# A two-layer vision tower: the embedding in two token halves, attention weights split by columns, one-pass spreads and merges

## The diff under test

Three things are done. First, the embedding's input is laid out so that the first token half with the weights comes in six transfers and the second half in two more behind them; TensorE makes the first half's sums, and then the second half's, with the first half's mean and variance among them; the second half's mean and variance stand among the value products. Second, the query, key and value weights are split into high and low parts by halves of their columns instead of halves of their rows, ScalarE makes each half in a step of its own, and the shares of VectorE and GpSimd and their places in the order change with it. Third, the spreads and all merges of whole 128-row tiles (and the last one of 80 rows) are written as transposes with an identity matrix instead of float32 products; the one tile that straddles the halves keeps its product.

```diff
-        FB = D + NP * B
+        FB = D + NPC
 
         def wlin_s(k):
             return vreg[:, k * FB:k * FB + D]
 
-        def patch_s(k):
-            return vreg[:, k * FB + D:(k + 1) * FB]
+        def patch_s(k, c):
+            o = k * FB + D if c == 0 else KF * FB + k * NPC
+            return vreg[:, o:o + NPC]
+
+        def patch_at(k, c):
+            return slice((k * C + c) * NPC, (k * C + c + 1) * NPC)
...
+        PART = [(2, 0, NC - 2 * P, 2 * P), (2, NC - 2 * P, P, 0)]
+        WHOLE = [[(0, 0), (1, P)], [(3, 3 * P - NC), (4, 4 * P - NC)]]
...
+        def columns(a, p, h):
+
+            return pat(a[:], p * W1 + h * (INNER // 2), [INNER, KD], [1, INNER // 2])
...
+            if (L, c) == (0, 1):
+                return bank(7, NC)
...
+            for i in range(C):
+                r = slice(KF * FB + i * KF // C * NPC, KF * FB + (i + 1) * KF // C * NPC)
+                sp.dma_start(vreg[:, r], blocks[:, r]).then_inc(d_late[i], 16)
+            sp.dma_start(cb[:, 0:CB_ID], const[:, 0:CB_ID]).then_inc(s["d_bias_in"], 16)
+            sp.dma_start(tb[0:BUCKETS, :], table).then_inc(s["d_bias_in"], 16)
...
-                r = slice(p * W1 + W1 // 2, (p + 1) * W1)
-                pool.wait_ge(w_hi[p], 2 if p == 2 else 1)
-                if p == 0:
-                    pool.wait_ge(s["ln_lo"], 1)
-                g.tensor_tensor(wl[:, r], ws[:, r], wh[:, r].bitcast(F32), ALU.subtract).then_inc(s["up_lo"], 1)
+                h = 0 if p == 2 else 1
+                pool.wait_ge(w_hi[p], 2)
+                g.tensor_tensor(columns(wl, p, h), columns(ws, p, h), columns(wh, p, h).bitcast(F32),
+                                ALU.subtract).then_inc(s["up_lo"], 1)
...
+            def columns_high(p, h):
+                act.wait_ge(d_w[p], 16)
+                a.activation(columns(wh, p, h), columns(ws, p, h), ACT.Copy).then_inc(w_hi[p], 1)
+
             for k in range(FULL, KF):
                 act.wait_ge(d_patch[k], 16)
-                for o, x, n in ((wh, wlin_s(k), D), (patch_h, patch_s(k), B * NP)):
-                    a.activation(o[:, k * n:(k + 1) * n], x, ACT.Copy).then_inc(s["tok_hi"], 1)
-            act.wait_ge(d_w[2], 16)
-            for k in range(KD):
-                r = slice(2 * W1 + k * INNER, 2 * W1 + (k + 1) * INNER)
-                a.activation(wh[:, r], ws[:, r], ACT.Copy).then_inc(w_hi[2], 1)
-            act.wait_ge(d_w[1], 16)
-            w_high(1, W1)
+                a.activation(wh[:, k * D:(k + 1) * D], wlin_s(k), ACT.Copy).then_inc(s["tok_hi"], 1)
+                a.activation(patch_h[:, patch_at(k, 0)], patch_s(k, 0), ACT.Copy).then_inc(s["tok_hi"], 1)
+            for k in range(FULL, KF):
+                act.wait_ge(d_late[k // (KF // C)], 16)
+                a.activation(patch_h[:, patch_at(k, 1)], patch_s(k, 1), ACT.Copy).then_inc(s["tok_hi"], 1)
...
-            def norm(L):
-                square(L, 0)
-                square(L, 1)
-                root(L, 0)
-                root(L, 1)
-                high(L, 0)
-                act.wait_ge(d_w[0], 16)
-                act.wait_ge(s["tok_mm"], 4)
-                w_high(0, W1)
-                high(L, 1)
...
+            square(0, 0)
+            columns_high(2, 1)
+            root(0, 0)
+            columns_high(2, 0)
+            high(0, 0)
+            columns_high(1, 0)
+            act.wait_ge(s["tok_mm"], 4)
+            columns_high(0, 0)
+            v_evac(0)
+            columns_high(1, 1)
+            square(0, 1)
+            columns_high(0, 1)
+            v_evac(1)
+            root(0, 1)
+            high(0, 1)
+            v_evac(2)
...
+            def columns_low(p, h, ready):
+                dve.wait_ge(w_hi[p], ready)
+                sub(columns(wl, p, h), columns(ws, p, h), columns(wh, p, h)).then_inc(w_lo[p], 1)
+
+            def patch_low(k, c, split):
+                dve.wait_ge(s["tok_hi"], split)
+                sub(patch_l[:, patch_at(k, c)], patch_s(k, c), patch_h[:, patch_at(k, c)]).then_inc(s["tok_lo"], 1)
...
+            SPLIT0 = 2 * (KF - FULL)
             for k in range(FULL, KF):
-                for j, (o, x, h, n) in enumerate(((wl, wlin_s(k), wh, D), (patch_l, patch_s(k), patch_h, B * NP))):
-                    r = slice(k * n, (k + 1) * n)
-                    dve.wait_ge(s["tok_hi"], 2 * (k - FULL) + j + 1)
-                    sub(o[:, r], x, h[:, r]).then_inc(s["tok_lo"], 1)
+                r = slice(k * D, (k + 1) * D)
+                dve.wait_ge(s["tok_hi"], 2 * (k - FULL) + 1)
+                sub(wl[:, r], wlin_s(k), wh[:, r]).then_inc(s["tok_lo"], 1)
+                patch_low(k, 0, 2 * (k - FULL) + 2)
+            patch_low(FULL, 1, SPLIT0 + 1)
+            patch_low(FULL + 1, 1, SPLIT0 + 2)
...
+            def embedded(i):
+                m, c = MC[i]
...
-            def norm(L):
-                centre(L, 0)
-                centre(L, 1)
-                dve.wait_ge(s["bias_mm"], 1)
-                v.tensor_copy(bias_t, bank(5, REL)[0:HEADS, :]).then_inc(s["bias_ev"], 1)
-                dve.wait_ge(w_hi[2], 1)
-                w_low(2, INNER)
-                normal(L, 0)
-                low(L, 0)
-                normal(L, 1)
...
+            embedded(0)
+            embedded(1)
+            patch_low(FULL + 2, 1, SPLIT0 + 3)
+            patch_low(FULL + 3, 1, SPLIT0 + 4)
+            centre(0, 0)
+            columns_low(2, 1, 1)
+            dve.wait_ge(s["bias_mm"], 1)
+            v.tensor_copy(bias_t, bank(5, REL)[0:HEADS, :]).then_inc(s["bias_ev"], 1)
+            normal(0, 0)
+            embedded(2)
+            embedded(3)
+            low(0, 0)
+            columns_low(1, 0, 1)
+            centre(0, 1)
+            columns_low(0, 0, 1)
             v_evac(0)
+            normal(0, 1)
+            v_evac(1)
             low(0, 1)
-            v_evac(1)
-            dve.wait_ge(w_hi[1], 1)
-            w_low(1, W1 // 2)
-            dve.wait_ge(w_hi[0], 1)
-            w_low(0, W1 // 2)
...
-            for k in range(FULL):
-                pe.wait_ge(d_patch[k], 16)
-                for i, (m, c) in enumerate(MC):
-                    mm(bank(4 + i, NPC), wlin_s(k)[:, m * P:(m + 1) * P], patch_s(k)[:, c * NPC:(c + 1) * NPC],
-                       start=(k == 0), stop=False)
-            for k in range(FULL, KF):
-                pe.wait_ge(s["tok_lo"], 2 * (k - FULL) + 2)
-                for i, (m, c) in enumerate(MC):
-                    w_ = slice(k * D + m * P, k * D + (m + 1) * P)
-                    x_ = slice(k * NP * B + c * NPC, k * NP * B + (c + 1) * NPC)
-                    w = three(bank(4 + i, NPC), wh[:, w_], wl[:, w_], patch_h[:, x_], patch_l[:, x_],
-                              False, k == KF - 1)
-                    if k == KF - 1:
-                        w.then_inc(s["tok_mm"], 1)
...
+            def embed(k, c):
+                for m in range(KD):
+                    o = bank(4 + KD * c + m, NPC)
+                    if k < FULL:
+                        mm(o, wlin_s(k)[:, m * P:(m + 1) * P], patch_s(k, c), start=(k == 0), stop=False)
+                    else:
+                        w_ = slice(k * D + m * P, k * D + (m + 1) * P)
+                        w = three(o, wh[:, w_], wl[:, w_], patch_h[:, patch_at(k, c)], patch_l[:, patch_at(k, c)],
+                                  False, k == KF - 1)
+                        if k == KF - 1:
+                            w.then_inc(s["tok_mm"], 1)
+
+            for k in range(KF):
+                if k < FULL:
+                    pe.wait_ge(d_patch[k], 16)
+                else:
+                    pe.wait_ge(s["tok_lo"], 2 * (k - FULL) + 2)
+                embed(k, 0)
+            pe.wait_ge(d_late[0], 16)
+            embed(0, 1)
             pe.wait_ge(s["const_set"], 3)
             pe.wait_ge(s["cls_set"], 1)
             mean(0, 0)
-            mean(0, 1)
-            pe.wait_ge(s["d_oh"], 16)
-            pe.wait_ge(s["d_table"], 16)
-            mm(ps[0:HEADS, 5, 0:REL], tb[0:BUCKETS, :], cb[0:BUCKETS, CB_OH:CB_OH + REL],
-               start=True, stop=True).then_inc(s["bias_mm"], 1)
-            variance(0, 0)
-            variance(0, 1)
+            embed(1, 1)
+            for k in range(FULL, KF):
+                pe.wait_ge(s["tok_lo"], 2 * (KF - FULL) + k - FULL + 1)
+                embed(k, 1)
+                if k == FULL:
+                    variance(0, 0)
+                    pe.wait_ge(s["d_bias_in"], 32)
+                    mm(ps[0:HEADS, 5, 0:REL], tb[0:BUCKETS, :], cb[0:BUCKETS, CB_OH:CB_OH + REL],
+                       start=True, stop=True).then_inc(s["bias_mm"], 1)
...
             value_full(0, 0)
+            mean(0, 1)
             pe.wait_ge(w_lo[2], 1)
+            pe.wait_ge(s["ln_lo"], 1)
+            value(0, 1)
             pe.wait_ge(s["up_lo"], 1)
-            pe.wait_ge(s["ln_lo"], 1)
-            for g in range(VG):
-                for n in range(2):
-                    if g + n > 0:
```

(71 more changed lines are left out.)

## The program it belongs to

```python
# embedding: K = 768 features of a patch, six slices of 128
x = x.reshape(b, C, HP, P, WP, P).transpose(0, 2, 4, 1, 3, 5).reshape(b, N, F)
h = concat([cls, einsum('bnf,df->bnd', x, W_lin) + b_lin], axis=1) + position_embeddings
# attention, 16 heads of 64
n = layernorm(h)
q, k, v = shape(n @ w_q), shape(n @ w_k), shape(n @ w_v)
attn = softmax(einsum('bhqd,bhkd->bhqk', q, k) + position_bias)
h = h + einsum('bhqk,bhkd->bhqd', attn, v) @ w_o
# experts: the two best of seven by the router, and a shared one
h = h + sum_over_experts(combine * swiglu(layernorm(h))) + shared_swiglu(layernorm(h))
```

## The kernel as it stood

| | |
|---|---|
| median of 3 runs | 318.24 us (318.24 to 318.69) |
| the profiled execution | 319.41 us, span 317.0 us |
| TensorE products busy | 306.0 us, 97% of the span |
| VectorE / ScalarE / GpSimd busy | 190.7 / 186.8 / 155.8 us |
| granted TensorE clock | 1.0 on the mean over the span |
| DMA | 46.03 MB, 145 GB/s on the mean |

### Its profile

How to read it: one execution, slowest core, us unless ns; L and a number is a source line. 1 busy time by engine, 2 the same in 40 slices (tenths; PEclk the granted TensorE clock), 3 DMA queues, 4 the chain that set the end, 5 groups by cost and what they waited for, 6 DMA issues and landing times.

```text
span 317.0 us, 7412 instructions
## 1 busy us (share of the span) xinstructions
PE 306.0 (97%) x3112; PEld 281.4 (89%) x3112; DVE 190.7 (60%) x360; ACT 186.8 (59%) x315; POOL 155.8 (49%) x141
## 2 busy tenths in 40 slices
PE   8989999799999999999999999999999999999895
PEld 7946878699998999999999999999999999976673
DVE  0677135465654696856837775655747586646862
ACT  2683434656545686457597666657475554468561
POOL 6053013664442325465958595867686876000223
PEclk9999999999999999999999999999999999999999
DMA  7956426924000621549584838384858552000002
GB/s 268 407 119 169 96 74 196 284 110 136 2 4 2 198 69 67 179 117 327 179 264 135 276 113 294 104 279 139 270 160 264 163 167 79 11 4 0 0 0 81
DMA packets 32149, 46.03 MB, mean 145 GB/s; under 512 B 4240, under 2 KB 19696, under 8 KB 32112
## 3 DMA queue, kind: packets, MB, share of 16 engines
q1 hardware_dynamic: 29712, 41.71, 41.9%
q0 software_dynamic: 960, 2.43, 2.3%
q10 hardware_dynamic: 1440, 1.38, 1.5%
HBM read 38.22 MB, written 5.71 MB: 139 GB/s over the span
## 4 chain that ended last, share of the span: by engine, by line
PE 81%; DVE 6%; POOL 5%; ACT 3%; issue 3%; DMA 1%; DVEq 0%; POOLq 0%; ACTq 0%
PE ps L1528 20%; PE ps L1530 19%; PE ps L1529 19%; PE ps L1868 6%; PE ps L1700 3%; PE ps L1671 3%; PE ps L1565 2%; PE ps L1558 2%; DVE w_lo L990 2%; POOL w_lo L488 2%; POOL v_region L545 2%; PE ps L1543 1%; DMA v_region<-expert_out,row_i 1%; PE ps L1536 1%; PE ps L1656 1%
## 5 line engine op out<-in xcount | busy, mean ns | idle before, releaser
L1528 PE MATMUL ps<-c_region,w_hi 128*128 128x224 f32 (+2 forms) x304 | 87.7, 289 | 0.0
L1530 PE MATMUL ps<-c_region,w_lo 128*128 128x224 f32 (+2 forms) x304 | 85.3, 280 | 0.0
L1529 PE MATMUL ps<-c_region,w_hi 128*128 128x224 f32 (+2 forms) x304 | 85.3, 280 | 0.0
L481 POOL TENSOR_TENSOR w_lo<-w_stage,w_hi 128x512 fp32r<-128x512 f32 x30 | 48.3, 1628 | 29.8 <-ACT w_hi L719 29.7
L1528 PEld LDWEIGHTS ps<-c_region,w_hi 128*128 128x128 f32 x304 | 58.1, 191 | 0.6 <-DVE c_region L990 0.3
L1529 PEld LDWEIGHTS ps<-c_region,w_hi 128*128 128x128 f32 x304 | 58.1, 191 | 0.2
L1530 PEld LDWEIGHTS ps<-c_region,w_lo 128*128 128x128 f32 x304 | 58.0, 191 | 0.0
L719 ACT ACTIVATE w_hi<-w_stage 128x1024 fp32r<-128x1024 f32 (+1 forms) x42 | 49.7, 1196 | 2.6 <-DVE v_region L1374 2.6
L990 DVE TENSOR_TENSOR c_region<-s_region,c_region 128x448 fp32r<-128x448 f32 (+1 forms) x44 | 37.2, 847 | 17.4 <-ACT c_region L846 12.3
L488 POOL TENSOR_TENSOR w_lo<-w_stage,w_hi 128x512 fp32r<-128x512 f32 x28 | 38.0, 1386 | 8.3 <-ACT w_hi L719 8.3
L1528 PE MATMUL ps<-xn_hi,w_hi 128*128 128x296 f32 x128 | 40.0, 313 | 0.6 <-DVE w_lo L990 0.6
(11 more groups left out here) (186 smaller groups left out, 603.3 us busy)
## 6 DMA issues: line engine op xcount, KB each, us to landing
w_stage<-in_w_gate SPq DMA_DIRECT2D x17, 512.0 KB, 5.1
w_stage<-in_w_up SPq DMA_DIRECT2D x17, 512.0 KB, 4.8
w_stage<-in_w_down SPq DMA_DIRECT2D x8, 1024.0 KB, 5.5
v_region<-in_blocks SPq DMA_DIRECT2D x6, 416.0 KB, 5.6
expert_rows<-zeros SPq DMA_DIRECT2D x1, 1792.0 KB, 9.5
v_region<-expert_rows SPq DMA_DIRECT2D x1, 1344.0 KB, 8.0
expert_out<-v_region ACTq DMA_DIRECT2D x6, 224.0 KB, 3.8
w_stage<-in_w_v SPq DMA_DIRECT2D x1, 1024.0 KB, 7.9
```

Source lines behind the costliest of these rows:

```text
L481: w = g.tensor_tensor(wl[:, r], ws[:, r], wh[:, r].bitcast(F32), ALU.subtract)
L1528: mm(o, a_h, b_h, start=start, stop=False)
L1529: mm(o, a_h, b_l, start=False, stop=False)
L1530: return mm(o, a_l, b_h, start=False, stop=stop)
```

## A guess before measuring

The prediction took TensorE to set the pace at the front and GpSimd's fetches to bound the chain ahead of the merge. It summed 318.24 - 1.4 (front) - 0.5 (merges) = 316.3 us, range 314.9 to 317.7.

## Measured

Run time stayed within half a per cent, down by 0.37%.

The changed kernel takes 317.51 us (median of 20 runs, 316.42 to 319.55); the kernel before, in 20 runs beside it, 318.68 us. The ratio is 0.9963, 95% interval [0.9949, 0.9977]: faster by 0.23 to 0.51%, about 1.2 us. The forecast was a gain of 1.9 us.

A forecast was written before the change was run, and what follows sets the result against it.

The forecast's parts named there:

- The direction: Whole kernel: it gets faster, chance 0.80; within 0.2% 0.12, slower 0.08.
- the old waits: Front, TensorE: gaps of 0.45 us for the squares and 0.98 us for the normalised values get other products over them.
- the front's size: Front, up to the first projection: 1.4 us saved of TensorE's 2.05 us of named gaps.
- the new waits that the prediction expected: Front: some new waits open, as VectorE and ScalarE serve more steps in a fixed order; no separate size given.
- the way to the other side: Front, VectorE: second-half splits precede first-half sums; transfers some 3 us late delay the first mean, giving 319.5 us; slower 0.08.
- the same work, only earlier or by columns: Front, weight splits: their work stays the same, only moved earlier or cut by columns; no cost of their own was given.
- The shift reaches the end: Front to end: TensorE goes straight on into projections and scores, so the front's 1.4 us reaches the end.
- The spreads' saving is lost ahead of the fetches: Near the end: two spreads save 10 records, about 1.1 us, all lost because TensorE would only wait longer for GpSimd's fetches.
- The merges give 0.5 us: Near the end: merges save 8 records, about 0.8 us, mostly on the path, so 0.5 us counts.

## Review

### Why the prediction was wrong in its sizes

Three terms are used here. The front is everything up to the first of the query and key products, the first projection; a split makes the low part of an operand; and near the end a spread copies slot numbers and weights over the partitions, and a merge adds the rows that GpSimd fetched into the sums.

The forecast was a gain of 1.9 us, 1.4 from the front and 0.5 from the merges, with nothing from the spreads. The kernel got faster by about 1.2 us (0.9963 [0.9949, 0.9977]). The direction held, and the old waits closed as argued; the sizes did not hold.

**The step that failed is the front's size: that of TensorE's 2.05 us of gaps 1.4 would be saved.** This left 0.65 us for what stays and for the new waits that the prediction expected. The old waits for the squares and the normalised values did vanish. But the new order opened or kept two others, 1.07 us ahead of the first mean and 0.72 us ahead of the first projection, so the named idle time went from 2.05 to 1.79 us only: 0.26 us saved. With the front alone the kernel took 317.77 us, ratio 0.9975 [0.9959, 0.9991]; added to the new spreads and merges it moved the ratio from 0.9974 to 0.9963. So the front gave some 0.35 to 0.8 us, and in the traces the first projection came only 0.17 us sooner on the mean of two profiles each (31.68 and 31.31 before, 31.23 and 31.43 after).

**Main cause of the shortfall: VectorE became the engine that the front waits for, twice.** Each was shown by an edit of its own.

- VectorE took a split of the second half's patches ahead of the first half's embedding sums, and that split waited for the second late transfer (ScalarE started on it at 10.68 us; TensorE had the sums at about 10.9). With this one split moved behind the sums, and nothing else, the kernel took 316.26 us, 0.9921 [0.9900, 0.9941], the wait ahead of the first mean fell from 1.07 to 0.44 us, and the mean started 1.17 us after ScalarE took up that transfer in place of 2.21 us. The prediction had named this order as the way to the other side, but only for transfers some 3 us late, giving 319.5 us; it cost about 1 us with a transfer that ScalarE took up at 10.68 us, because the sums stood ready then and VectorE did not turn to them.
- GpSimd's splits of the key and query weights, the last of which had run from 24.74 to 27.14 us, came to run together from 23.27 to 29.01 us, beside the second half's norm. VectorE's normalising took 2.18 us beside them and 0.78 us without; its weight split 2.86 and 1.21. With these splits held until the norm was done the kernel took 316.56 us, 0.9935 [0.9915, 0.9956], the wait ahead of the projection was gone, and from the first mean to the projection it took 17.46 us in place of 18.34. The prediction held that the splits are "the same work, only earlier or by columns"; it did not price that two engines slow each other. The rows to price it were in the trace before: VectorE's split of 128x1024 elements took 2.13 us and its low part 1.57 us where GpSimd ran beside them, and that low part 0.78 us where it did not.

These are those rows of the kernel before, GpSimd's and then VectorE's:

```profile
15.38 4.83 POOL L496 TENSOR_TENSOR w_lo<-w_stage,w_hi 128x1024 fp32r<-128x1024 f32 x2 [9.63 <-ACT w_hi L625]
24.74 2.40 POOL L496 TENSOR_TENSOR w_lo<-w_stage,w_hi 128x1024 fp32r<-128x1024 f32 x1 [4.52 <-ACT w_hi L616]
```

```profile
19.16 2.13 DVE L990 TENSOR_TENSOR w_lo<-w_stage,w_hi 128x1024 fp32r<-128x1024 f32 x1
...
22.88 0.78 DVE L990 TENSOR_TENSOR xn_lo<-xn_f,xn_hi 128x592 fp32r<-128x592 f32 x1 [0.81 <-ACT xn_hi L646]
...
26.20 1.57 DVE L990 TENSOR_TENSOR xn_lo<-xn_f,xn_hi 128x592 fp32r<-128x592 f32 x1
```

With both waits taken away the first projection started at 29.53 us and the kernel took 315.44 us, 0.9881 [0.9838, 0.9924]: 2.1 us below the change as it was made by the medians (317.51 to 315.44), 2.6 by the ratios, with an interval that holds both. The traces show 1.70 us of this at the first projection and 2.02 us at the first fetch (254.11 to 252.09 us).

**The shift reaches the end:** held. The projection was 0.45 us sooner in the profile of the change, the first fetch 0.52 us (254.63 to 254.11 us); with both waits gone 2.15 and 2.54 us.

**The spreads' saving is lost ahead of the fetches:** mostly. The transposes brought TensorE to the first merge 12.5 us after the first fetch began, the products 13.3 to 13.4 us. The merge then started 12.94 to 13.46 us after it in five kernels with transposes, 13.66 and 13.28 us in the two with products: by the means, some 0.35 us of about 0.9 was kept, an estimate, as the two ranges overlap. The forecast had TensorE waiting for the fetches in any case; with products it was itself nearly the last (0.25 us of wait, and none with the front alone).

**The merges give 0.5 us:** mis-sized, they give about 0.16. From the first merge to the next product behind it it took 2.53 us both before (268.29 to 270.82) and after (267.08 to 269.61), as a new wait of 0.37 us for VectorE stands where the saving was; from the second merge, past the variance in it, to the first product of the next stage it took 4.36 us before (277.60 to 281.96) and 4.20 after (276.40 to 280.60). The new spreads and merges put alone into the kernel before took 317.72 us, 0.9974 [0.9963, 0.9986], about 0.8 us; 0.35 + 0.16 explain 0.5 of it, and the rest stays open within that interval. This part was thus worth 0.8 us by itself and 0.4 us added to the new front (0.9975 to 0.9963). That the forecast of 0.5 us lies near is luck: each of its two terms was off.

### What to carry to other kernels

When work is put into TensorE's gaps, list for each engine that feeds it the new order of its steps, and ask of every step whether it waits for something later than what the next step needs: such an engine takes its steps in order (here sums ready at about 10.9 us were added from 11.81), and a ready sum behind a late transfer is a gap on TensorE. Price steps of VectorE by rows taken beside the same neighbour: what GpSimd does at that time can more than double them (0.78 to 2.18 us here). A saving in instructions on TensorE counts only until TensorE waits for another engine: the first merge became 0.37 us shorter, and TensorE then waited 0.37 us for VectorE.

### What the runs showed of the hardware

VectorE and GpSimd did not share the time when both subtracted: by the ends of their instructions they took turns by whole instructions. In the change GpSimd's first split ran from 23.27 to 25.66 us (2.39 us; alone one takes 2.38). VectorE's split issued at 23.88 us ended at 26.74, 1.08 us after that, near its 1.21 us alone. GpSimd's second split, issued at 25.72 us, then ended at 29.00, 2.26 us later, and VectorE's normalising, begun at 27.45, at 29.63, 0.63 us after that. VectorE's copy out of the sums between them (26.66 us, 0.68 us) was as long as without GpSimd. The first half's low part shows the same: issued at 20.39 us beside GpSimd's split of the value weights (19.13 to 21.51 us), it ended at 22.14, 0.63 us after it. The Trainium skill, on the page "SBUF — State Buffer", section "SBUF: two separate sides", says that the pair of ports which the two share is an exclusive lock held for a whole instruction, for VectorE operations with two inputs in SBUF among others, when GpSimd's operation reads SBUF too; this trace agrees, with the ends above.

The first microseconds vary by themselves. With the same old front the first mean started at 16.06 and at 15.33 us and the first projection at 31.68 and at 31.31 us. TensorE had no wait between its first product and that mean in either profile. Its sixteen plain float32 products of the embedding took 4.78 us in the one, the first three 0.67 to 0.69 us each, and 4.04 us in the other, none over 0.41 us; the rows give a granted clock of 1.00 for both. With the new front the first eight took 2.71 us in the profile of the change and 2.11 with the front alone. The transfers vary too: ScalarE received its first patches at 6.73 and 6.37 us there, and in the five profiles with the new layout of the input between 5.14 and 6.05 us. A gain of a few tenths at the front can't be read from one profile; the distance from a transfer to the step that waits for it can, as it came to 2.21 us in each of three profiles.

A float32 transpose left one record where a product of the same size left two: five records 0.1 us apart for a spread where there were ten 0.11 us apart, so the spread took about half the time on TensorE (0.67 us from start to end, before 1.25).
